# A decoder layer on one core: weight splits moved from GpSimd to ScalarE and VectorE, a scan behind the keys, and attention exponentials taken by PSUM bank

**Profiler page.** How to read it: one execution, slowest core, us unless ns; L and a number is a source line. 1 busy time by engine, 2 the same in 40 slices (tenths; PEclk the granted TensorE clock), 3 DMA queues, 4 the chain that set the end, 5 groups by cost and what they waited for, 6 DMA issues and landing times.

```text
span 979.9 us, 17523 instructions
## 1 busy us (share of the span) xinstructions
PE 922.0 (94%) x5688; PEld 772.0 (79%) x5688; DVE 680.0 (69%) x1706; ACT 513.7 (52%) x1221; POOL 428.6 (44%) x420
## 2 busy tenths in 40 slices
PE   6899889999999969999999899999999999889998
PEld 4678678787878858888888778887888888778887
DVE  6879978476767687776767456667777667745553
ACT  5477651404040437767676734465766666654442
POOL 5436560022220387767676300007776767631110
PEclk9899899999999999999999899999999999999999
DMA  6201023000000000000001020000000000000001
GB/s 242 76 17 65 0 66 109 5 1 0 0 1 1 23 0 2 3 21 0 22 0 35 15 102 15 4 27 1 2 24 0 22 0 17 23 15 17 31 25 47
DMA packets 15732, 26.34 MB, mean 27 GB/s; under 512 B 1658, under 2 KB 12272, under 8 KB 14912
## 3 DMA queue, kind: packets, MB, share of 16 engines
q1 hardware_dynamic: 15680, 25.69, 7.9%
HBM read 20.53 MB, written 2.10 MB: 23 GB/s over the span
## 4 chain that ended last, share of the span: by engine, by line
PE 69%; DVE 16%; ACT 6%; issue 3%; POOL 2%; SPq 2%; DMA 1%; ACTq 0%; DVEq 0%; POOLq 0%
PE bank L1636 30%; PE bank L2015 6%; PE bank L1969 5%; PE bank L1870 5%; PE bank L1993 5%; PE bank L1979 4%; ACT probs L1503 3%; PE bank L1956 2%; DVE conv L727 2%; PE bank L1814 1%; PE bank L1833 1%; PE bank L2003 1%; SPq L363 1%; DVE y L852 1%; PE bank L2088 1%
## 5 line engine op out<-in xcount | busy, mean ns | idle before, releaser
L1503 ACT ACTIVATE probs<-bank,row_min 128x256 f32<-128x256 f32 (+1 forms) x256 | 110.4, 457 | 119.4 <-DVE row_min L1094 119.4
L586 POOL TENSOR_TENSOR norms<-norms,minus_half 128x16 f32<-128x16 f32 x32 | 93.6, 2924 | 2.7
L1094 DVE CUSTOM_DVE_ANT_0 bank<-bank,mask 128x256 f32<-128x256 f32 (+1 forms) x256 | 90.7, 426 | 5.7 <-PE bank L1969 5.6
L1636 PE MATMUL bank<-wqkv_hi,x_hi 128*128 128x512 f32 x192 | 81.9, 427 | 1.8 <-DVE rot L1070 1.1
L1636 PE MATMUL bank<-wqkv_lo,x_hi 128*128 128x512 f32 x192 | 76.3, 397 | 0.0
L1636 PE MATMUL bank<-wqkv_hi,x_lo 128*128 128x512 f32 x192 | 75.6, 394 | 0.0
L1231 DVE SCALAR_TENSOR_TENSOR hidden<-bank,lcols,hidden 128x512 f32<-128x512 f32 (+1 forms) x48 | 36.0, 749 | 51.9 <-PE bank L1636 28.2
L568 POOL TENSOR_TENSOR q_tok<-rot 128x512 f32<-128x512 f32 x32 | 41.2, 1288 | 57.7 <-DVE rot L1070 57.7
L1979 PE MATMUL bank<-ident,probs 128*128 128x128 f32 x448 | 62.4, 281 | 3.9 <-ACT probs L1503 3.9
L1115 DVE TENSOR_TENSOR inner<-inner,bank 128x256 f32 (+1 forms) x32 | 13.5, 421 | 73.4 <-PE bank L2015 73.4
L1636 PE MATMUL bank<-t_hi,wm_hi 128*128 128x512 f32 x160 | 63.6, 397 | 0.0
(11 more groups left out here) (266 smaller groups left out, 2640.3 us busy)
## 6 DMA issues: line engine op xcount, KB each, us to landing
w_stage<-in_wm_l_dram SPq DMA_DIRECT2D x8, 534.0 KB, 3.5
w_stage<-in_wqkv_dram SPq DMA_DIRECT2D x2, 1536.0 KB, 7.4
out_dram<-stream SPq DMA_DIRECT2D x8, 256.0 KB, 2.4
inner<-in_w_gate_dram SPq DMA_DIRECT2D x1, 1152.0 KB, 10.1
stream<-in_x_dram SPq DMA_DIRECT2D x2, 512.0 KB, 5.7
stream<-in_x_dram SPq DMA_DIRECT2D x1, 1024.0 KB, 12.4
ew<-in_pos_bias_dram SPq DMA_DIRECT2D x1, 1024.0 KB, 14.4
inner<-in_w_x_dram SPq DMA_DIRECT2D x1, 1024.0 KB, 6.9
```

What stands on the lines that cost most here:

```text
L586: pool.tensor_tensor(norms[:, 2, :], norms[:, 1, :], minus_half[:, :], ALU.pow).then_inc(c_rn, 1)
L1094: dve.tensor_tensor_reduce(logits, logits, mask[:, 2 * P - nk:2 * P], 1.0, FAR, ALU.add, ALU.min, row_min[:, w % 2, 2 * i + e:2 * i + e + ...
L1503: act.activation(probs[:, i, e, 0:nk], logits, ACT.Exp, bias=row_min[:, w % 2, h:h + 1], scale=-1.0, accum_out=row_sum[:, w % 2, h:h + 1]) ...
L1636: ins = pe.matmul(out, stationary, moving, start=(first and i == 0), stop=(last and i == len(terms) - 1))
```

**Old kernel.**

- median of 3 runs: 983.0 us (981.55 to 983.55)
- profiled execution: 981.63 us, its span 979.9 us
- TensorE busy: 922.0 us (94%)
- VectorE busy: 680.0 us (69%)
- ScalarE busy: 513.7 us (52%)
- GpSimd busy: 428.6 us (44%)
- chain that ended last: PE 69%, DVE 16%, ACT 6%, issue 3%, POOL 2%, SPq 2%
- recurrence and start of the AFT: about 0 to 165 us
- attention windows of layer 0: about from 370 us

**Task.**

```python
x = x + recurrent(layernorm(x))         # W_in, causal conv of 4 taps, W_g, scan, gelu gate, W_out
x = x + aft(layernorm(x), ctx)          # q,k,v; exp(k), exp(pos_bias*band); num/den; MLP; two layernorms
for l in range(2):                      # 8 heads of 64, windows of 128
    x = x + attention(shift(x)) @ wo[l]
    x = x + mlp(shift(x))
# in the recurrence
alpha = exp(-8 * softplus(forget_base) * sigmoid(forget))
beta = sqrt(1 - alpha**2 + 1e-6)
h = scan(alpha, beta * sigmoid(inp) * xb)       # h[t] = alpha[t] * h[t-1] + xs[t]
# in the AFT
w = pos_bias * (abs(i - j) < 64);  ew = exp(w - max(w));  ek = exp(k - max(k))
y = sigmoid(q) * (ew @ (ek * v)) / (ew @ ek)
```

**Modification.** Weight splits: ScalarE rounds the gate weights and VectorE subtracts, behind the low part of batch 0's convolution; TensorE waits for each third of them inside its first gate product, no longer for all ahead of it. The AFT's q, k, v weights are rounded by ScalarE and subtracted by VectorE after batch 2's recurrence; its MLP weights are rounded by ScalarE and subtracted by GpSimd, once the first denominator of batch 0 is there. GpSimd's two passes of the band are apart, the first behind the gate weights' split, the second behind the low part of batch 2; the embedding's bias waits for the last batch's scan inputs. For the last batch VectorE makes the keys' values and sums ahead of the scan. ScalarE copies two of batch 2's three convolution inputs ahead of batch 0's square root, and its waits for buffers are by chunk. Batch 3's transposes go one gate product later. In the windows masks and exponentials go by bank: two masks, then their two exponentials may start, where four masks of a half had to be done.

```diff
+        x_pieces = [(w_qkv_hi[:, i, :, :], w_qkv_lo[:, i, :, :]) for i in range(3)]
+        x_pieces += [(w_1_hi[:, k:k + 1, h * (FH // 2):(h + 1) * (FH // 2)],
+                      w_1_lo[:, k:k + 1, h * (FH // 2):(h + 1) * (FH // 2)]) for k in range(KD) for h in range(2)]
+        def raw_piece(i, like):
+            return w_raw[:, i * T:(i + 1) * T].rearrange("p (k n) -> p k n", k=like.shape[1])
         C_ZERO = 2
...
             rstd_of(1)
-            pool.wait_ge(n_norm, 2 * TT)
-            pool.wait_ge(wg_in, 16)
-            for k in range(KR):
-                raw_k = w_raw[:, WIN_COLS + k * 2 * RH:WIN_COLS + (k + 1) * 2 * RH]
-                pool.tensor_scalar(w_gate_hi[:, k, :], raw_k, 1.0, 0.0, ALU.mult, ALU.add).then_inc(wg_hi, 1)
-                pool.wait_ge(wg_hi, k + 1)
-                pool.tensor_tensor(w_gate_lo[:, k, :], raw_k, w_gate_hi[:, k, :].bitcast(F32), ALU.subtract)\
-                    .then_inc(wg_split, 1)
             round_conv(0)
-            pool.wait_ge(pos_in, 16)
-            for n, (step, ch) in enumerate(((P, 1), (-P, -1))):
+            def keep_band(n):
+                step, ch = ((P, 1), (-P, -1))[n]
                 pool.wait_ge(e_band, n)
...
                     .then_inc(e_band, 1)
+            pool.wait_ge(pos_in, 16)
+            pool.wait_ge(wg_split, KR)
+            keep_band(0)
             def keep_emb(b):
...
-            pieces = [(w_qkv_hi[:, i, :, :], w_qkv_lo[:, i, :, :]) for i in range(3)]
-            pieces += [(w_1_hi[:, k:k + 1, h * (FH // 2):(h + 1) * (FH // 2)],
-                        w_1_lo[:, k:k + 1, h * (FH // 2):(h + 1) * (FH // 2)]) for k in range(KD) for h in range(2)]
-            def raw_piece(i, like):
-                return w_raw[:, i * T:(i + 1) * T].rearrange("p (k n) -> p k n", k=like.shape[1])
-            def split_x(which):
-                for i in which:
-                    hi = pieces[i][0]
-                    pool.tensor_scalar(hi, raw_piece(i, hi), 1.0, 0.0, ALU.mult, ALU.add).then_inc(wx_hi, 1)
-                for i in which:
-                    hi, lo = pieces[i]
+            def split_w1():
+                for i in range(3, 7):
+                    hi, lo = x_pieces[i]
                     pool.wait_ge(wx_hi, i + 1)
...
             rstd_of(2)
+            pool.wait_ge(a_tp_lo, KD * 3)
+            keep_band(1)
             round_conv(1)
...
             gate_products(1)
-            pool.wait_ge(wx_in, 64)
-            split_x(range(3))
             rstd_of(NB)
...
             pool.wait_ge(aft_in, 48)
+            pool.wait_ge(a_xs, 9)
             keep_emb(0)
...
             keep_emb(1)
-            pool.wait_ge(e_tp, TT)
-            split_x(range(3, len(pieces)))
             pool.wait_ge(a_xs, 3 * NB)
...
             pool.wait_ge(e_beyond, 4)
+            pool.wait_ge(b_den, 1)
+            split_w1()
             rstd_affine(0, 0)
...
+                scan_inputs(b)
+                scan(b)
+            def scan_inputs(b):
                 dve.wait_ge(a_beta, b + 1)
...
                     dve.tensor_tensor(th_in[:, j, :], th_in[:, j, :], beta[:, j, :], ALU.mult).then_inc(a_xs, 1)
+            def scan(b):
                 if b == NB - 1:
...
             conv_taps(0, 2)
-            conv_low(0, 0)
-            conv_low(0, 1)
-            conv_low(0, 2)
+            for j in range(KR):
+                conv_low(0, j)
+            for k in range(KR):
+                dve.wait_ge(wg_hi, k + 1)
+                dve.tensor_tensor(w_gate_lo[:, k, :], w_raw[:, WIN_COLS + k * 2 * RH:WIN_COLS + (k + 1) * 2 * RH],
+                                  w_gate_hi[:, k, :].bitcast(F32), ALU.subtract).then_inc(wg_split, 1)
             dve.wait_ge(xr_in, 16)
...
                 conv_taps(b + 1, 2)
-                if b < NB - 2:
-                    low_part(b + 2, a_tp_out, a_tp_lo)
-                else:
+                if b == 0:
+                    low_part(2, a_tp_out, a_tp_lo)
+                if b == NB - 2:
                     dve.wait_ge(a_res, 2)
...
                 gated_input(b, 2)
+                if b == 1:
+                    low_part(3, a_tp_out, a_tp_lo)
                 for j in range(KR):
...
             low_part(0, b_tp_out, b_tp_lo)
+            for i in range(3):
+                hi, lo = x_pieces[i]
+                dve.wait_ge(wx_hi, i + 1)
+                dve.tensor_tensor(lo, raw_piece(i, hi), hi.bitcast(F32), ALU.subtract).then_inc(wx_lo, 1)
             dve.wait_ge(a_res, 4)
...
             keys_bias(0)
-            recurrence(NB - 1)
+            scan_inputs(NB - 1)
             keys_values(0)
             key_sums(0)
+            scan(NB - 1)
             last_products(NB - 1)
...
-            def masked(n, w, i, first=False):
+            def masked(n, w, half, e):
                 nk = 2 * P if w else P
-                wait_alone(dve, c_qk, 2 * n + i // 2 + 1)
-                for e in range(2):
+                if e == 0:
+                    wait_alone(dve, c_qk, 2 * n + half + 1)
+                for i in range(2 * half, 2 * half + 2):
                     logits = bank[SCORES[i // 2] + e][:, (i % 2) * 2 * P:(i % 2) * 2 * P + nk]
...
             def window(n, t, w, l, prev, one, two, three):
-                for i in range(KI):
-                    masked(n, w, i)
+                for half in range(2):
+                    for e in range(2):
+                        masked(n, w, half, e)
                 if prev:
...
-            def taps(b):
-                if b:
-                    act.wait_ge(a_conv, 3 * b)
-                if b > 1:
-                    act.wait_ge(a_xs0, 3 * b - 3)
-                    act.wait_ge(a_conv_lo, 3 * b - 3)
-                for j in range(KR):
+            def taps(b, js=range(KR)):
+                for j in js:
+                    if b:
+                        act.wait_ge(a_conv, 3 * (b - 1) + j + 1)
+                    if b > 1:
+                        act.wait_ge(a_xs0, 3 * (b - 2) + j + 1)
+                        act.wait_ge(a_conv_lo, 3 * (b - 2) + j + 1)
                     src = bank[2 + j % 4]
...
             gelu_gate(0, range(KR - 1, KR))
+            act.wait_ge(wg_in, 16)
+            for k in range(KR):
+                act.activation(w_gate_hi[:, k, :], w_raw[:, WIN_COLS + k * 2 * RH:WIN_COLS + (k + 1) * 2 * RH],
+                               ACT.Copy).then_inc(wg_hi, 1)
             act.wait_ge(fb_vec, 4)
...
                                    scale=m4sp[:, j:j + 1]).then_inc(a_exp, 1)
-                    if j == 1 and b < NB - 2:
+                    if j == 1 + b and b < NB - 2:
                         transposed_out(b + 2)
...
                     act.activation(beta[:, j, :], alpha[:, j, :], ACT.Square).then_inc(a_sq, 1)
+                if b == 0:
+                    taps(2, range(2))
                 act.wait_ge(a_sq, 3 * b + 3)
...
             for b in range(NB - 1):
-                taps(b + 1)
+                taps(b + 1, range(2 * (b == 1), KR))
                 gelu_gate(b + 1)
...
             transposed_emb(0)
+            act.wait_ge(wx_in, 64)
+            for i in range(3):
+                hi = x_pieces[i][0]
+                act.activation(hi, raw_piece(i, hi), ACT.Copy).then_inc(wx_hi, 1)
             gates(NB - 1)
...
             exp_q(0, 1)
+            for i in range(3, 7):
+                hi = x_pieces[i][0]
+                act.activation(hi, raw_piece(i, hi), ACT.Copy).then_inc(wx_hi, 1)
             by_token(0)
...
-            def exps(n, w, i):
-                u = 4 * n + i
+            def exps(n, w, half, e):
                 nk = 2 * P if w else P
-                act.wait_ge(c_tt, 8 * n + 4 * (i // 2) + 4)
-                if not (isinstance(n, int) and n == 0):
-                    act.wait_ge(c_pt, u - KI + 1)
-                for e in range(2):
+                act.wait_ge(c_tt, 8 * n + 4 * half + 2 * e + 2)
+                if e == 0 and not (isinstance(n, int) and n == 0):
+                    act.wait_ge(c_pt, 4 * n - KI + 2 * half + 2)
+                for i in range(2 * half, 2 * half + 2):
                     h = 2 * i + e
...
             def window(n, w, l, prev, one, two, three):
-                exps(n, w, 0)
-                exps(n, w, 1)
-                exps(n, w, 2)
-                exps(n, w, 3)
+                for half in range(2):
+                    for e in range(2):
+                        exps(n, w, half, e)
                 if two:
...
                                 pe.wait_ge(a_conv_lo, 3 * b + k + 1)
+                            if b == 0 and u == 0:
+                                pe.wait_ge(wg_split, k + 1)
                             ins = product(bank[2 + (u + 2) % 4][:, :], [
...
                         ins.then_inc(a_full, 1)
-                    if j == 1 and b < NB - 2:
+                    if j == 1 + b and b < NB - 2:
                         transpose_in(b + 2)
...
             inputs(1)
-            pe.wait_ge(wg_split, KR)
```

**After the run.** The edit saved 1.6% of the run time.

The kernel after takes 967.07 us (median of 4 runs, 965.64 to 967.96), the kernel before 982.84 us (median of 4, 981.55 to 983.55). The ratio is 0.984 with a 95% interval of 0.9823 to 0.9857: 15.8 us, or 1.6%, faster. The profiled execution took 965.64 us, its span 963.9 us; it is the fastest of the four, so leads read from its trace come out a little larger (16.0 us at the end) than the 15.8 us of the medians.

The account below looks back on a forecast made before the run. The prediction took TensorE, busy 94% of the span, as the bound, with only its idle time to win. 4.5 + 3.5 + 2 + 3 = 13 us off 983.0 gave 970 us, between 965 and 977 us.

Parts of the forecast that it names:

- The premise that only idle time can be won: Whole kernel: TensorE is busy 94% of the span, so the change can win back only its idle time.
- The gate split: Batch 0's taps and low part: about 4.5 us earlier without GpSimd's splits, ending TensorE's 4.5 us wait; counted 4.5 us.
- Batch 3's taps and low parts: Some 3.7 us and 2 us of slowed VectorE work go; TensorE waits there for conv_lo and embedding; counted 3.5 us.
- The last scan inputs: Three products at 135.30 us, 4.88 to about 1.9 us: 3 us, less 1 us for splits landing beside reciprocals or on VectorE.
- The keys ahead of the scan: Last batch: ends a TensorE wait of 2.5 us, but VectorE's sum of work stays; counted nothing.
- The windows: Four waits for exponentials, 3.9 us in all; two masks less ahead bring 0.85 us each; counted 3 us.
- The way in which the time could have ended slower: Masks and exponentials on neighbouring banks slow each other half a us in each of 32 windows: +16 us, ending at 986 us.

**Why the prediction was right, and where its terms were mis-sized.**

**The main cause.** GpSimd's weight splits slowed VectorE wherever it read two tensors of SBUF beside them, and for the most part VectorE set the pace from 14 to 166 us. In the traces the lead, by which the kernel after is ahead at a point of the program, is 11.8 of 16.0 us by 153 us of the span. With GpSimd given dummy work of the gate split's size beside the first taps, and nothing else changed, six taps took 10.28 us instead of 4.79 us and the kernel 974.26 instead of 967.07 us: 7.2 us. With only the gate weights' split taken off GpSimd, and the rest as before, the kernel took 977.32 instead of 982.6 us: 5.3 us. With the AFT's splits back on GpSimd it took 972.49 us: 5.4 us, of which a wait of 2.66 us on VectorE for a GpSimd memset that these splits hold up is order and not slowed work. With the masks and exponentials of the windows in their old order it took 970.6 us: 3.5 us. These are no clean shares: the dummy work comes on top of subtractions that VectorE keeps. Gate split, AFT splits and windows add up to 14.2 us of the 15.8 us with 5.3 us for the gate split, and to 16.1 us with 7.2 us, so at most some 1.6 us are left for the rest. Of the rest the band's place and ScalarE's early copies weren't run by themselves. The Trainium skill's page "SBUF — State Buffer", section "Who interferes with whom", says that a VectorE instruction with two SBUF inputs contends with a GpSimd instruction that reads SBUF, while one with a single SBUF input outside the two-port modes doesn't; by that rule the trace agrees, with taps at 10.28 us beside the work and 4.79 us without, and a reciprocal (one input) at 3.35 us both alone and beside GpSimd's subtractions.

**The premise that only idle time can be won: it failed.** The forecast held that with TensorE busy 94% of the span the change can win back only TensorE's idle time. The span fell by 16.0 us and TensorE's busy time by 7.5 us of it, with the same 5688 matmuls: some of them ran at 2.4 GHz instead of 1.2 GHz. The forecast had no term for the clock.

**The gate split: 4.5 us forecast, a term mis-sized.** The forecast took TensorE's wait of 4.5 us for batch 1's low part as the size of the gain from faster taps. At batch 0's scan inputs the lead is 4.6 us, but by other terms. The low part came 5.8 us earlier, the taps alone giving 5.5 us. TensorE then ran batch 1's products at 2.4 GHz (granted clock 1.00), where the kernel before had a mean granted clock of 0.51 from 25 to 32 us, and ScalarE's last tanh of batch 0 came 6.9 us earlier (44.60 against 51.47 us). Of that 2.3 us went again: four ScalarE copies for batch 2 (47.46 to 49.86 us) now stand ahead of batch 0's square root, which comes only 4.6 us earlier (51.17 against 55.74 us). That last part is read from the trace and wasn't run by itself. The step that failed is to size an early delay by the wait that it causes next: the split moved alone gave 5.3 us, and the same slowdown put back by dummy work cost 7.2 us.

**Batch 3's taps and low parts: 3.5 us forecast, 3.7 us measured in net, by other parts than forecast.** From batch 3's taps to batch 2's scan inputs the lead grows by 5.9 us. Of the 3.7 us counted for six taps 2.7 us came (8.25 to 5.60 us), an addition behind them gave 1.1 us (1.78 to 0.68 us), and the low parts gave the 2 us counted (4.04 to 1.89 us). Then 2.2 us are lost, because GpSimd's addition of the embedding's bias was moved from beside the low parts to beside the scan, which went from 4.50 to 6.66 us. The forecast had no such loss. With GpSimd's wait ahead of that addition taken out, the low parts took 4.05 us and the scan 4.50 us, and the time was 967.46 us, the same within the noise. That the net came out near the forecast is luck in part.

**The last scan inputs: 2 us forecast in net, 4.1 us measured.** The three products that make batch 3's scan inputs gave 2.6 us (4.88 to 2.27 us), where 3 us were counted, and the scan behind them 0.4 us (3.81 to 3.45 us). For work that lands on VectorE or beside its reciprocals the forecast gave 1 us back. The losses were 3.3 us: VectorE took over 1.9 us of subtractions, and its last products with the gate went from 1.89 to 3.30 us, as they now stand beside GpSimd's rounding and subtraction of another operand (134.40 to 136.88 us), which stood beside the scan before; the reciprocals weren't slowed at all. What the forecast lacked is two waits of VectorE that ended: 2.2 us for TensorE's key products and 2.1 us for ScalarE's square root. By the trace both hung on the last gate product, which had started behind a wait of 2.4 us and at half clock (0.57 from 110 to 118 us); after the change it ran at full clock.

**The keys ahead of the scan: nothing forecast, and nothing measured.** With the scan first again the kernel took 966.39 us.

**The windows: 3 us forecast, 3.5 us measured, most of the reason missed.** The forecast took 0.85 us off each of TensorE's four waits for the exponentials. They fell from 3.9 to 2.4 us, 1.5 us in all, so this term was mis-sized by half. In its place one step from residual to residual in most batches is 0.3 us shorter (12.33 against 12.62 us), which the forecast left out, as TensorE shows no wait for exponentials there, and the last three steps of a layer are 0.9 us shorter at full clock (27.5 against 28.4 us). That the sum came out near the forecast is luck. The way in which the time could have ended slower, masks and exponentials that slow each other, didn't come: one exponential takes 457 ns before and after, one mask 426 and 425 ns.

**Where the half clock fell.** In the kernel before the two stretches of half clock from 25 to 32 and from 112 to 117 us each followed a wait of TensorE for VectorE, 4.5 and 2.4 us long, and each was gone where its wait was gone. The forecast took the waits and not what came behind them. At the ends of the layers it is chance in part: in the trace of the kernel before some 2.1 us are lost to half clock at the end of layer 0 (30.6 against 28.4 us), in that of the kernel after 1.5 us at the end of layer 1 (29.0 against 27.5 us).

**What to carry to other kernels.**

Where VectorE is the engine that sets the pace, compare one of its groups in two places, with GpSimd busy and idle: if six taps take 10.3 us in one and 4.6 us in the other, take work off GpSimd there, even when VectorE itself takes a part of it. Put what must stay on GpSimd beside VectorE instructions with at most one SBUF input, such as a reciprocal; beside a scan it only moves the loss. Look for where the work that stays on GpSimd will then stand: here 2.2 us were lost again at a scan and 1.4 us at three products. And size an early delay by how far the next engine's work moves, the clock behind its wait included, not by the wait alone.

**What the runs showed of the hardware that was not expected.**

- A scan is slowed by GpSimd too. Three scans of 128x512 took 3.45 us with GpSimd idle, 4.50 us with three GpSimd products starting beside them, and 6.66 us with the embedding's addition and then a product beside them.
- GpSimd's pass over the band slows VectorE as well. With only the gate split moved, three low parts took 4.03 us and three subtractions of 128x768 took 4.40 us beside it; in the kernel after, where the band stands elsewhere, they took 2.31 and 2.68 us.
- The half clock isn't the same in each run of nearly the same program. At the wait of 2.2 us for batch 3's low part, the kernel after stayed at full clock in its profile, while the kernel with the windows' old order, which is the same program up to there, had a mean clock of 0.86. The first row is of the kernel after, the second of the one with the old order:

```profile
72.00:84.00 12.00, 9.72 (x42) 7.42 (x41) 11.93 (x16) 7.88 (x11) 3.45 (x3) 1.00 0.00 0
```

```profile
72.00:84.00 12.00, 9.72 (x35) 7.41 (x34) 11.93 (x18) 6.61 (x9) 2.83 (x3) 0.86 0.00 0
```

  The clock at the start differs as well. In the kernel with the old order the matmuls of the first input products are issued each 0.43 us until 16.9 us, in the kernel after only until 13.9 us. At the AFT's first sum the former is 2.4 us later: 1.6 us of it are there at batch 1's low part (23.67 against 22.11 us), 1.3 us of which come from the start's half clock, and 0.8 us more come behind the stretch above. That execution, at 973.08 us, was the slowest of its four. Differences of 1 or 2 us between single traces are of the size of such stretches and don't tell two kernels apart.
